# Key pieces first, and the output projection in two halves in the adapter bank

## The chip, the core and the metric

The kernel runs on one core of one Trainium2 chip. The metric is the device time of one execution in microseconds (us); lower is better. A core has five engines that work through their own instruction queues, each strictly in order, and wait for each other through semaphores: TensorE (PE, with PEld for its weight loads), VectorE (DVE), ScalarE (ACT), GpSimd (POOL) and SyncE (SP, which here only issues transfers). PSUM, where TensorE writes its results, has eight banks of 128 x 512 fp32.

## What is computed

A small transformer block over 8 entries of 128 tokens, width 128, in fp32. Cut to what matters here:

```python
# per batch entry b of 8: x[b] is 128 x 128
c  = cond(x, type)                      # mixture of expert and shared feed-forwards, gated
q, k, v = c @ Wq, c @ Wk, c @ Wv        # 128 x 1024 each: 16 heads of 64
att = softmax(q k^T / 8) @ v            # first attention, no mask
x2 = x + att @ Wo + bo                  # output projection, residual
u  = layernorm(x2 + adapter(x2, lang)) * gamma + beta
y  = layernorm(u) * ln1_w               # second attention: 16 heads of 8, causal
u2 = u + attention2(y) @ c_proj
z  = layernorm(u2) * ln2_w
out = x2 + u2 + moe(z)                  # top 2 of 8 experts
```

## The kernel before

After a first phase of feed-forwards (to about 57 us) the eight entries pass through a pipeline of steps, written out by hand. In step s, `at_step(s)` (line 238) names the entry in each stage: pn = s + 1 is projected to q, k and v; n1 = s has its scores and exponentials of the first attention; c1 = s - 1 has its probabilities transposed, multiplied with v and sent through the output projection; a = s - 2 passes the adapter, the layer norms and `project2`; n2 = s - 4 and c2 = s - 5 are the same two stages of the second attention; r = s - 6 is normed and routed; the expert pieces (`moe_in`, `moe_out`) fill steps 7 to 12. A step has four slots g = 0 to 3, one for each group of four heads, and an end. Step s begins with the first `transpose_probs(0, c1, 0)`: step 1 at 95.82 us, step 2 at 117.77, step 3 at 139.44, step 4 at 159.69, step 5 at 182.30, step 6 at 206.15, step 7 at 230.11, step 8 at 254.93. Step 0 begins with `score1` at 74.42.

On TensorE (loop at line 752), a slot runs `transpose_probs(0, c1, g)` (four heads), `score1(n1, g)` (line 582), in slot 0 the adapter's transpose, `project(pn, g)`, `values1(c1, g - 1)` (line 609), then the second attention's transposes, `score2` and `values2(c2, g - 1)` (line 674). Behind slot 3 the step's end runs, in this order: `values1(c1, 3)`, `values2(c2, 3)`, `project(pn, 4)`, `y_transpose(a)` (line 640), `output1(c1)` (line 618, eight matmuls), `z_transpose(r)` (line 690), `project2(a)` (lines 645 to 647), `project(pn, 5)`, `output2(c2)`, with pieces of the experts in steps 7 and later.

`project(b, j)` (line 549) makes one of six pieces, j = 0 to 5: the two halves of q, the two of k (line 566), the two of v (line 569). All six are written to the one bank `b_proj`, so a piece waits until the one before it is evacuated: q by ScalarE in slots 0 and 1 (`evac_q`, line 892), k by VectorE in slots 2 and 3 (`evac_k`, line 1084, two copies), v by ScalarE at the end (`evac_v`, line 899).

ScalarE, in a slot, copies the transposed probabilities of c1 (`evac_probs`, line 886), runs `exponentials(0, n1, g)` (line 877, four), then its `evac_q`, then the same two for the second attention. `exponentials` waits for the row maximum of VectorE (`rowmax`, line 1068), which waits for `score1`; since `score1` has one bank, `score1(n1, g + 1)` waits for the exponentials of g. VectorE, in a slot, runs the row maximum, in slot 0 the copy x2T, the `evac_k` of the slot, in slot 2 the adapter's norm, in slots 0 and 1 of step 2 and slot 0 of steps 3 and 4 a `combine` (lines 1030, 1032: the gated mixture of a later entry), in slot 2 `evac_o(c1, 0)` (line 1092, half of `values1`'s bank `b_out1` to `oT1`), in slot 1 the adapter's residual and variance, in slot 3 y. At the end it runs `evac_o(c1, 1)`, the copies oT2 and yT, x2 (line 1233, output plus residual), qk and v (lines 1242, 1246). GpSimd normalises the probabilities and splits q and k of the second attention.

The output projection is written over the first columns of `b_out1`, the bank of `values1`, so it waits for both `evac_o`, and the next step's `values1` waits for x2. `project2` is written to the adapter's bank, `b_adapt`. The y transpose goes to `b_adapt` too; `b_out2` holds `values2`, `output2`, the z transpose and the router's logits.

## Time and profile before

| | |
|---|---|
| Time, median of 3 runs | 370.59 us (369.1 to 371.54) |
| The profiled execution's own time | 369.03 us |
| Its span, first to last instruction | 367.1 us |
| TensorE busy | 331.1 us, 90% |
| VectorE busy | 204.5 us, 56% |
| ScalarE busy | 198.0 us, 54% |
| GpSimd busy | 116.6 us, 32% |
| Granted TensorE clock, mean | 0.991 of full speed |

In the rows below, times are microseconds from the span's start unless marked ns. A row of the timeline has the start, the duration, the engine, the line of the kernel, the operation, what it writes and reads, shapes and count; in brackets the idle time of that engine before it and what ended it. fp32 matmuls count twice, so eight records are four matmuls. The ends of matmuls are modelled: a row's duration can reach over the next one's start.

### The profile page before, as it was taken

How to read it: one execution, taken by the hardware profiler on the slowest of the kernel's cores; microseconds unless marked ns; L12 is line 12 of the kernel's file. 1: busy time of each engine (PE TensorE's matmuls, PEld its weight loads, DVE VectorE, ACT ScalarE, POOL GpSimd, SP SyncE). 2: the span in 40 equal slices, each digit the busy share in tenths (PEclk: the TensorE clock that was granted, in tenths of full speed). 3: DMA queues.
4: the chain of work that ended last, by engine and by line, in shares of the span. 5: the costliest groups of instructions: out<-in, count | busy, mean ns of one | idle time of the engine just before them, and what ended most of it. 6: DMA issues, size and time to landing. Idle time of an engine off the chain costs nothing.

```text
span 367.1 us, 7251 instructions
## 1 busy us (share of the span) xinstructions
PE 331.1 (90%) x2372; PEld 253.5 (69%) x2372; DVE 204.5 (56%) x604; ACT 198.0 (54%) x697; POOL 116.6 (32%) x171
## 2 busy tenths in 40 slices
PE   3999999999999879898898998989998889989896
PEld 2456966666797657586586886648677677867796
DVE  3612234624344774857549477686765856663543
ACT  1211123153654545457587586895748569867241
POOL 8000200011222144434645636665235434230100
PEclk9999999999999999999999999999999989999989
DMA  4994670520006011313041131321302132000000
GB/s 127 307 343 122 170 228 3 147 64 0 0 2 229 2 28 56 67 56 68 24 109 27 42 67 27 84 51 46 66 0 75 35 91 35 0 17 0 18 0 16
DMA packets 47657, 26.12 MB, mean 71 GB/s; under 512 B 22788, under 2 KB 44164, under 8 KB 47492
## 3 DMA queue, kind: packets, MB, share of 16 engines
q1 hardware_dynamic: 47188, 25.58, 25.9%
q8 instruction: 20, 0.33, 0.4%
q14 instruction: 17, 0.14, 0.1%
q10 hardware_dynamic: 432, 0.08, 0.1%
HBM read 21.97 MB, written 3.67 MB: 70 GB/s over the span
## 4 chain that ended last, share of the span: by engine, by line
PE 67%; DVE 14%; ACT 9%; issue 6%; DMA 1%; SPq 0%; DVEq 0%; ACTq 0%
PE bank L717 8%; PE bank L582 7%; PE bank L486 6%; PE bank L566 6%; PE bank L504 6%; PE bank L594 5%; PE bank L735 5%; PE bank L618 4%; PE bank L516 4%; PE bank L490 4%; PE bank L569 3%; ACT prob L877 3%; DVE negmax L1068 3%; DVE k L1084 2%; PE bank L609 2%
## 5 line engine op out<-in xcount | busy, mean ns | idle before, releaser
L1068 DVE TENSOR_REDUCE negmax<-bank 128x4 f32<-128x512 f32 x64 | 44.1, 690 | 40.8 <-PE bank L582 24.2
L411 POOL TENSOR_TENSOR prob<-prob,rinv 128x512 f32<-128x512 f32 x32 | 33.3, 1042 | 93.5 <-DVE rinv L1074 93.4
L877 ACT ACTIVATE prob<-bank,negmax 128x128 f32<-128x128 f32 x128 | 45.0, 364 | 25.5 <-DVE negmax L1068 25.5
L886 ACT ACTIVATE probT<-bank 128x512 f32<-128x512 f32 x64 | 37.8, 594 | 4.4 <-PE bank L594 4.2
L582 PE MATMUL bank<-k,q 128*128 128x256 f32 x128 | 34.1, 389 | 2.9 <-ACT prob L877 2.8
L717 PE MATMUL bank<-sT,hid_all 128*128 128x256 f32 x128 | 35.7, 417 | 0.3 <-ACT xTw L905 0.3
L735 PE MATMUL bank<-hid_all,xTw 128*128 128x128 f32 x256 | 35.1, 281 | 0.0
L905 ACT ACTIVATE xTw<-bank 128x512 f32<-128x512 f32 x32 | 19.0, 597 | 29.8 <-PE bank L717 25.7
L735 PEld LDWEIGHTS bank<-hid_all,xTw 128*128 128x128 f32 x256 | 31.9, 192 | 3.6 <-issue 2.4
L1002 DVE TENSOR_SCALAR hid_all<-bank 128x512 f32<-128x512 f32 x20 | 13.8, 692 | 34.2 <-PE bank L486 17.8
L1147 DVE SCALAR_TENSOR_TENSOR sT<-bank,wtok,sT 128x128 f32<-128x128 f32 x64 | 19.4, 345 | 18.8 <-PE bank L735 18.7
L717 PEld LDWEIGHTS bank<-sT,hid_all 128*128 128x128 f32 x128 | 24.4, 208 | 4.8 <-ACT xTw L905 1.7
L582 PEld LDWEIGHTS bank<-k,q 128*128 128x128 f32 x128 | 22.0, 190 | 8.2 <-ACT prob L877 5.0
L411 POOL TENSOR_TENSOR ew<-ew,rinv 128x512 f32<-128x512 f32 x16 | 16.7, 1044 | 31.0 <-DVE rinv L1074 31.0
L877 ACT ACTIVATE ew<-bank,negmax 128x128 f32<-128x128 f32 x64 | 22.7, 373 | 6.9 <-DVE negmax L1068 6.9
L877 ACT ACTIVATION_READ_ACCUMULATOR prob<-bank,negmax 128x1 f32 x128 | 25.9, 203 | 0.0
L877 ACT ACTIVATE sw<-bank,negmax 128x128 f32<-128x128 f32 x64 | 22.7, 379 | 5.1 <-DVE negmax L1068 5.1
L486 PE MATMUL bank<-xT,sw 128*128 128x512 f32 x48 | 24.7, 662 | 0.8 <-ACT hid_all L830 0.7
L830 ACT ACTIVATE hid_all<-bank 128x512 f32<-128x512 f32 x20 | 12.0, 599 | 23.0 <-PE bank L486 13.6
L899 ACT ACTIVATE v<-bank 128x512 f32<-128x512 f32 x16 | 9.6, 598 | 26.4 <-PE bank L569 26.4
L411 POOL TENSOR_TENSOR sw<-sw,rinv 128x512 f32<-128x512 f32 x16 | 16.7, 1044 | 22.0 <-DVE rinv L1074 21.9
L609 PE MATMUL bank<-probT,v 128*64 128x128 f32 x256 | 20.4, 284 | 3.5 <-DVE oT L1092 3.4
(149 smaller groups left out, 676.1 us busy)
## 6 DMA issues: line engine op xcount, KB each, us to landing
ew<-in_L_cond_expert_wi SPq DMA_DIRECT2D x8, 512.0 KB, 3.9
ew<-in_L_cond_expert_wo SPq DMA_DIRECT2D x8, 512.0 KB, 5.2
k_dram<-pieces SPq DMA_DIRECT2D x24, 96.0 KB, 1.7
ew<-q_dram SPq DMA_DIRECT2D x24, 96.0 KB
ew<-k_dram SPq DMA_DIRECT2D x24, 96.0 KB
hid_all<-in_L_ffn_w SPq DMA_DIRECT2D x1, 1024.0 KB, 4.9
sw<-in_L_cond_share_wi SPq DMA_DIRECT2D x3, 256.0 KB, 5.0
sw<-in_L_cond_share_wo SPq DMA_DIRECT2D x3, 256.0 KB, 5.6
```

Source lines behind the costliest of these rows:

```text
L411: g.tensor_tensor(part, part, rinv[t][b % 2][:, heads].unsqueeze(2).broadcast_to([P, HG, P]), ALU.mult).then_inc(norm_done[t], 1)
L486: last = mm(hidden_bank(n)[:, :], swi[:, i, j * P:(j + 1) * P], xT[:, grp * GB:(grp + 1) * GB, :], start=True, stop=True)
L504: last = mm(shared_bank(si)[:, :], swo[:, i, c, :], hid[n % 8][:, :], start=(c == 0), stop=(c == FC - 1))
L566: last = mm(b_proj[:, c * P:(c + 1) * P], w[:, ch * P:(ch + 1) * P], cT[:, b, :], start=True, stop=True)
L582: last = mm(b_score[0][:, c * 256:(c + 1) * 256], q1[b % 2][:, ch, :], k1[b % 2][:, ch, :, :], start=True, stop=True)
L609: last = mm(b_out1[odd * DH1:(odd + 1) * DH1, (ch % 4) * P:(ch % 4 + 1) * P], v1[b % 2][:, head * DH1:(head + 1) * DH1], probT[0][m % 2][: ...
L717: last = mm(hidden_moe(n)[:, c * GM * P:(c + 1) * GM * P], mw1[:, (e * MC + c) * P:(e * MC + c + 1) * P], zT[:, g * GM:(g + 1) * GM, :], s ...
L735: last = mm(moe_bank(k)[:, bb * P:(bb + 1) * P], hM[k % 4][:, (c * GM + bb) * P:(c * GM + bb + 1) * P], mw2[:, e * MC + c, :], start=(c == ...
L877: last = a_(prob[t][b % 2][:, head, :], shown, ACT.Exp, bias=negmax[t][b % 2][:, head:head + 1], accum_out=rowsum[t][b % 2][:, head:head + 1])
L886: a_(probT[t][m % 2][:, :, :], b_probT[t][:, :], ACT.Copy).then_inc(pT_done[t], 1)
L1068: v.tensor_reduce(negmax[t][b % 2][:, g * HG:(g + 1) * HG], shown[:, :].rearrange("p (h k) -> p h k", h=HG), AX.X, ALU.max, negate=True).t ...
L1147: last = v.scalar_tensor_tensor(acc[:, b, :], moe_bank(k)[:, bb * P:(bb + 1) * P], wtok[:, b, e:e + 1], acc[:, b, :], op0=ALU.mult, op1=AL ...
```

## The change

The pieces of the projection come in the order k, k, q, q, v, v: `evac_k` moves to slots 0 and 1 of VectorE, `evac_q` to slots 2 and 3 of ScalarE, still behind `exponentials(0, n1, g)`. The output projection is written to `b_adapt` and issued in two halves of four matmuls; the first needs only the first `evac_o`, x2 is made when both are done, and `values1` of the next step waits for the two `evac_o` alone. The y transpose goes to `b_out2`, columns 384 to 512. At the step's end TensorE runs `project(pn, 4)`, `values1(c1, 3)`, first output half, `values2(c2, 3)`, `y_transpose`, `project(pn, 5)`, second output half, then `z_transpose` and `project2`. New waits: `project2` for x2 of c1, the oT2 copy for the y transpose, `z_transpose` for the yT copy. `evac_v` may start two `values1` groups earlier than before. The diff, cut to its core:

```diff
 def project(b, j):
                 elif j in (1, 2):
-                    pe.wait_ge(qv_evac, 4 * b + j)
-                elif j in (3, 4):
-                    pe.wait_ge(k_evac, 2 * b + j - 2)
-                elif j == 5:
-                    pe.wait_ge(qv_evac, 4 * b + 3)
+                    pe.wait_ge(k_evac, 2 * b + j)
+                elif j:
+                    pe.wait_ge(qv_evac, 4 * b + j - 2)
-                    w = wq_s if j < 2 else wk_s
+                    w = wk_s if j < 2 else wq_s
 def values1(b, g):
                 if g == 0 and b:
-                    pe.wait_ge(x2_done, b)
+                    pe.wait_ge(oT_done, 2 * b)
-            def output1(b):
-                pe.wait_ge(ld_wo, 32)
-                pe.wait_ge(oT_done, 2 * b + 2)
-                for c in range(NCH):
-                    last = mm(b_out1[:, 0:D], oT1[:, c, :], wo_s[:, c, :], start=(c == 0), stop=(c == NCH - 1))
-                last.then_inc(wo_done, 1)
+            def output1(b, half):
+                pe.wait_ge(oT_done, 2 * b + 1 + half)
+                if half == 0:
+                    pe.wait_ge(ld_wo, 32)
+                    pe.wait_ge(expert_out, B)
+                    if b:
+                        pe.wait_ge(var_done, 2 * b - 1)
+                for c in range(half * NCH // 2, (half + 1) * NCH // 2):
+                    last = mm(b_adapt[:, 0:D], oT1[:, c, :], wo_s[:, c, :], start=(c == 0), stop=(c == NCH - 1))
+                if half:
+                    last.then_inc(wo_done, 1)
 def y_transpose(a):
-                nc.tensor.transpose(b_adapt[:, 384:512], y_s[:, :], ident[:, :]).then_inc(f1_mm, 1)
+                pe.wait_ge(gate_shift, 2)
+                nc.tensor.transpose(b_out2[:, 384:512], y_s[:, :], ident[:, :]).then_inc(f1_mm, 1)
 def project2(a):
                 pe.wait_ge(yT_done, a + 1)
+                pe.wait_ge(x2_done, min(a + 2, B))
 def z_transpose(b):
+                pe.wait_ge(yT_done, min(b + 5, B))
 TensorE, end of a step:
+                if pn is not None:
+                    project(pn, 4)
                 if c1 is not None:
                     values1(c1, NG - 1)
+                    output1(c1, 0)
                 if c2 is not None:
                     values2(c2, NG - 1)
-                if pn is not None:
-                    project(pn, 4)
                 if a is not None:
                     y_transpose(a)
+                if pn is not None:
+                    project(pn, 5)
                 if c1 is not None:
-                    output1(c1)
+                    output1(c1, 1)
                 moe(step, "a")
                 if r is not None:
                     z_transpose(r)
                 if a is not None:
                     project2(a)
-                if pn is not None:
-                    project(pn, 5)
 ScalarE:
 def evac_v(b, half):
-                    act.wait_ge(pv_done[0], NG * (b - 1))
+                    act.wait_ge(pv_done[0], NG * (b - 2) + 2 * half + 2)
                         exponentials(0, n1, g)
-                    if pn is not None and g < 2:
-                        evac_q(pn, g)
+                    if pn is not None and g >= 2:
+                        evac_q(pn, g - 2)
 VectorE:
-                    if pn is not None and g >= 2:
-                        evac_k(pn, g - 2)
+                    if pn is not None and g < 2:
+                        evac_k(pn, g)
                 if c2 is not None:
                     dve.wait_ge(pv_done[1], NG * (c2 + 1))
+                    if a is not None:
+                        dve.wait_ge(f1_mm, 5 * a + 4)
                     v.tensor_copy(oT2[:, :], b_out2[:, 0:P]).then_inc(oT2_done, 1)
-                    v.tensor_copy(yT[:, :], b_adapt[:, 384:512]).then_inc(yT_done, 1)
+                    v.tensor_copy(yT[:, :], b_out2[:, 384:512]).then_inc(yT_done, 1)
-                    v.tensor_tensor(x2[:, c1, :], b_out1[:, 0:D], xbo[:, c1, :], ALU.add).then_inc(x2_done, 1)
+                    v.tensor_tensor(x2[:, c1, :], b_adapt[:, 0:D], xbo[:, c1, :], ALU.add).then_inc(x2_done, 1)
```

The same reordering is made in the projection of entry 0 ahead of step 0, and `moe_in(5)`, which takes over `b_out1`, waits for the last `evac_o` in place of the last x2.

## Rows read from the trace of the kernel before

**Rows 1.** Page, part 1: busy us (share), instructions of each engine.

```profile
PE 331.1 (90%) x2372; PEld 253.5 (69%) x2372; DVE 204.5 (56%) x604; ACT 198.0 (54%) x697; POOL 116.6 (32%) x171
```

**Rows 2.** TensorE's waits, whole run: waiter, releaser, us, times, longest.

```profile
PE bank L609 <- DVE oT L1092: 3.4, 6, 1.0
PE bank L674 <- ACT probT L886: 2.5, 4, 0.7
PE bank L569 <- DVE k L1084: 2.5, 3, 1.0
PE bank L618 <- DVE oT L1092: 2.2, 5, 0.7
PE bank L640 <- DVE eT L1210: 1.6, 2, 0.9
```

**Rows 3.** Timeline, TensorE, end of step 3: start, us, what, idle before.

```profile
150.13 1.13 PE L582 MATMUL bank<-k,q 128*128 128x256 f32 x4 [0.26 <-ACT prob L877]
152.73 1.09 PE L609 MATMUL bank<-probT,v 128*64 128x128 f32 x16 [0.57 <-DVE oT L1092]
154.78 1.10 PE L569 MATMUL bank<-wv_s,cT 128*128 128x512 f32 x2 [0.95 <-DVE k L1084]
155.71 0.27 PE L640 MATMUL bank<-ident,eT 128*128 128x128 f32 x1
156.30 2.02 PE L618 MATMUL bank<-wo_s,oT 128*128 128x128 f32 x16 [0.31 <-DVE oT L1092]
158.16 0.39 PE L645 MATMUL bank<-yT,ca_s 128*128 128x128 f32 x2
159.69 0.60 PE L594 MATMUL bank<-ident,prob 128*128 128x128 f32 x4
```

**Rows 4.** Timeline: combines and row maxima in step 2, key copy in step 3.

```profile
122.79 0.29 DVE L1030 TENSOR_SCALAR cT<-eT,gl 128x128 f32<-128x128 f32 x1
...
124.16 0.68 DVE L1068 TENSOR_REDUCE negmax<-bank 128x4 f32<-128x512 f32 x1
...
125.14 1.83 DVE L1032 SCALAR_TENSOR_TENSOR cT<-sT,gl,cT 128x128 f32<-128x128 f32 x3
...
127.82 0.68 DVE L1068 TENSOR_REDUCE negmax<-bank 128x4 f32<-128x512 f32 x1
...
147.65 1.05 PE L566 MATMUL bank<-cT,wk_s 128*128 128x128 f32 x8
...
148.79 1.39 DVE L1084 COPY k<-bank 64x512 f32<-64x512 f32 x2 [0.17 <-issue]
```

**Rows 5.** Timeline, step 3, slots 0 and 1, and x2: links.

```profile
141.67 0.37 ACT L877 ACTIVATE prob<-bank,negmax 128x128 f32<-128x128 f32 x1 [0.94 <-DVE negmax L1068]
143.06 0.60 ACT L892 ACTIVATE q<-bank 128x512 f32<-128x512 f32 x1
143.23 1.13 PE L582 MATMUL bank<-k,q 128*128 128x256 f32 x4 [0.29 <-ACT prob L877]
144.40 0.69 DVE L1068 TENSOR_REDUCE negmax<-bank 128x4 f32<-128x512 f32 x1 [1.08 <-PE bank L582]
145.12 0.37 ACT L877 ACTIVATE prob<-bank,negmax 128x128 f32<-128x128 f32 x1 [0.77 <-DVE negmax L1068]
...
158.36 0.29 DVE L1233 TENSOR_TENSOR x<-bank,x_all 128x128 f32<-128x128 f32 x1 [2.01 <-PE bank L618]
```

**Rows 6.** Timeline, end of step 0: evacuation and piece it frees.

```profile
94.14 0.60 ACT L899 ACTIVATE v<-bank 128x512 f32<-128x512 f32 x1 [0.91 <-PE bank L569]
94.89 1.10 PE L569 MATMUL bank<-wv_s,cT 128*128 128x512 f32 x2 [0.78 <-ACT v L899]
```

**Rows 7.** Timeline: step 1's last exponentials, `project(2, 4)`; step 2's last score1.

```profile
111.55 0.37 ACT L877 ACTIVATE prob<-bank,negmax 128x128 f32<-128x128 f32 x1 [1.00 <-DVE negmax L1068]
113.31 1.10 PE L569 MATMUL bank<-wv_s,cT 128*128 128x512 f32 x2 [0.60 <-DVE k L1084]
...
130.09 1.13 PE L582 MATMUL bank<-k,q 128*128 128x256 f32 x4 [0.47 <-ACT prob L877]
```

More of the change, by code:

```diff
@@ L710, in moe_in @@
                 elif n == 5:
-                    pe.wait_ge(x2_done, B)
+                    pe.wait_ge(oT_done, 2 * B)
                 if e == 0:
@@ L888, in evac_q @@
             def evac_q(b, half):
-                act.wait_ge(proj_done, 6 * b + 1 + half)
+                act.wait_ge(proj_done, 6 * b + 3 + half)
                 if b >= 2:
@@ L912, in _ @@
             for j in range(6):
-                if j < 2:
-                    evac_q(0, j)
+                if j in (2, 3):
+                    evac_q(0, j - 2)
                 elif j >= 4:
@@ L1078, in evac_k @@
                 dve.wait_ge(pad_done, 2)
-                dve.wait_ge(proj_done, 6 * b + 3 + half)
+                dve.wait_ge(proj_done, 6 * b + 1 + half)
                 if b >= 2:
@@ L1155, in _ @@
             for j in range(6):
-                if j in (2, 3):
-                    evac_k(0, j - 2)
+                if j < 2:
+                    evac_k(0, j)
                 if j in up_in_projection:
```

## Prediction, made before the changed kernel had run

> **What bounds the kernel now.** I read the page's first part, then TensorE's waits, then the timeline of one step on TensorE, ScalarE and VectorE. The page: TensorE is busy for 90% of the span [rows 1]; the reader is to see that no other engine comes near. The change neither adds nor drops a matmul, so it can move the time only through TensorE's idle stretches, and it gains where a wait goes and loses where one comes. TensorE's waits [rows 2] show the candidates: the values product waits for `evac_o` (3.4 us, 6 times), values of the second attention for its evacuated probabilities (2.5), `project(pn, 4)` for the key copy (2.5, 3 times), the output projection for `evac_o` (2.2, 5 times), the y transpose for y (1.6, twice). 12.2 us in all: that is the ceiling of the purpose, 3.3% of the span.
>
> Step 3 [rows 3] shows the pattern of a step's end: values(2) and (3) at 152.73 after a wait, `project(pn, 4)` at 154.78 after a wait for the key copy, y transpose, the output projection at 156.30 after a wait, `project2`, `project(pn, 5)`, next step at 159.69. A wait costs more than the idle printed: `project(pn, 4)` is drawn 1.10 us long, yet its successor starts 0.93 later, and that overlap of 0.17 is lost wherever the successor waits. I add 0.1 us per wait, since shorter pieces overlap less.
>
> **What the change removes.** (a) `evac_k` leaves VectorE's slots 2 and 3, so `evac_o(c1, 0)` behind it comes 1.4 us sooner (one copy pair is 1.39 us [rows 4]) than the values product needs it. All of the 3.4 us goes but the wait of step 7, which has no projection, about 0.8: 2.6 in 5 waits. (b) The three waits for the key copy: 2.5. (c) The second attention's values now stand behind the first output half (half of 156.30 to 158.16 [rows 3], 0.93), which covers three waits of 0.7 of the 2.5: 2.1. (d) The output projection waits for `evac_o(c1, 1)` only at its second half. Between the two stand 0.93 of first half and, in steps 1 to 6, about 0.9 of `project(pn, 5)` (as 154.78 to 155.71); in step 8 only the values and the y transpose, still enough; in step 7 VectorE itself is late and about 0.4 stays: 1.8 in 4 waits. (e) The longer of the two y waits, in step 4, 0.9. Together 2.5 + 2.6 + 2.1 + 1.8 + 0.9 = 9.9 us in 16 waits, and with 0.1 for each 11.5 us.
>
> **What it adds at `project(pn, 4)`.** It now waits for `evac_q(pn, 1)`, which ScalarE runs in slot 3 behind `exponentials(0, n1, 3)`. Step 3 shows each link [rows 5]: from score1's start to the row maximum 1.17 (143.23 to 144.40), to the exponentials 0.72 (145.12), from the first exponential to the q evacuation 1.39 (141.67 to 143.06), and from an evacuation's start to the piece it frees 0.75 (94.14 to 94.89 [rows 6]). So the piece cannot start before score1(3) + 4.03. TensorE itself is free for it after one project piece and values(2): 152.73 - 150.13 - 0.57 idle + half of 1.09 = 2.57 after score1(3). The wait is 4.03 - 2.57 = 1.46 us, and queued behind it are values(3), the output half that was meant as filler, and everything to the step's end; nothing on TensorE can pass. With score1(3) 0.42 later (below), step 3 starts `project(pn, 4)` at 150.55 + 4.03 = 154.6 against 154.78 before: its old wait is only exchanged. Step 1, from its exponentials at 111.55 [rows 7]: 111.55 + 1.39 + 0.75 = 113.69, while TensorE is free at 113.31 - 0.60 - 0.54 = 112.17: 1.5. Step 2 again 1.45, step 4 about 1.6 (there score2(3) comes between, but ScalarE has also `evac_probs` in front). In steps 5 and 6 the second attention's work (transposes, score2, values) lies between and covers all but an estimated 0.15 each. Sum 6.3 us. Bounds: nothing, if the evacuation always came in time, and 1.6 in each of the six steps, 9.6; I take the middle one because it is four times the same chain of measured links.
>
> **What it adds at `project2`.** Output and `project2` now share the adapter bank, so `project2` waits for x2. VectorE starts x2 0.20 after the output projection's successor could start (158.16 to 158.36 [rows 3, 5]) and takes 0.29; TensorE restarts 0.15 after the operation that releases it ends (94.14 + 0.60 to 94.89 [rows 6]). 0.64 us, in steps 2 to 7 (in step 8 `moe_out` lies between), less 0.1 in steps 6 and 7 where `z_transpose` fills: 3.6. Before, x2 was needed only by the next step and cost nothing. Bounds: 0.49 without the restart, and 0.9, the longest output wait with its overlap: 2.9 to 5.4.
>
> **What it adds on VectorE in slots 0 and 1.** `evac_k` arrives there 1.14 after its piece starts and takes 1.43 with the gap (147.65, 148.79 [rows 4]). In steps 0, 1, 5 and 6 VectorE waits for TensorE there anyway, and that cover hides it. In steps 2, 3 and 4 `combine` (1.37, 122.79 to 124.16) stands behind it, and behind that the next row maximum, its exponentials and the next score1. Step 3: copy 141.99 to 143.42, combine to 144.82, row maximum 0.42 late, and so are score1(2) and (3). Step 2 has both a combine and the residual's variance in slot 1, and its row maximum at 127.82 follows VectorE work directly already; slot 0's copy is mostly swallowed by a wait for the gate's exponential there (I take a quarter as left, 0.35), slot 1's costs its 1.43 less some 0.5, since the combine there ran slow (1.83 for three of its four operations at 125.14, against 1.37 for all four of the other) and I take it as not slow again later. 1.25 late in all: score1(3) goes from 130.09 [rows 7] to about 131.34. Step 4 by the same reckoning 0.9. Sum 2.6 us. Bounds: nothing (all swallowed), and 2 x 1.43 in each of three steps, 8.6; the value is near the low end because row maxima in step 3 wait for TensorE half a microsecond or more.
>
> **Edits costed at nothing or nearly.** y in the second output bank: oT2's copy waits for the y transpose, which follows the values at once; only step 9's z transpose, which now waits for yT as well, loses one small copy, 0.25 (x2's add is 0.29). `evac_v`'s and values(0)'s earlier releases lie behind work in order. Step 0 has a wait more and a ReLU sooner; I let them cancel. No DMA moves: SP's and GpSimd's queues keep their order, and qk comes at the same distance from `project2`. If x2's wait were covered, `project2` would be bound by yT, done long before.
>
> **Sum.** Added 6.3 + 3.6 + 2.6 + 0.25 = 12.75; removed 11.5; net +1.2 us. The profiled execution took 369.03 us for a span of 367.1: 368.3 of span, 370.2 of its own time. Its time lies 1.6 below the median of the runs shown, 370.59, from which I forecast 371.8 us. My measure of no change is 1%, 3.7 us, about what the spread of the three runs (2.4 us) lets one tell.
>
> **Rivals.**
> 1. Faster: the wait for q never stands. If the relief of VectorE in slots 2 and 3 brings the last row maximum, and with it `evac_q(pn, 1)`, in front of TensorE, 6.3 us fall away: 365.5 us. For it speaks that rows 2 blame VectorE for most waits; against it the chain of 4.03 us against 2.57, each link measured where VectorE was idle. It is decided at a wait of about 0.4 instead of 1.5 in steps 1 to 4: below that the change is faster by over 1%. A rule points this way: the Trainium skill, Perfetto Trace Analysis, Optimizing Tensor Performance, Matmuls, has independent groups rotate through different PSUM banks so that one group's evacuation overlaps the next one's matmuls. The output projection now does so; were the rule's overlap to reach the projection too, the sum would be this rival's. By that rule the six pieces, which still share one bank, should show the evacuation between them, and the trace agrees: 0.78 us idle before 94.89 [rows 6]. Chance 0.12.
> 2. Slower: VectorE's queue in slots 0 and 1. If each of steps 3 to 6 loses one full copy pair (1.43) in front of a row maximum, that is 5.7 in place of the 1.3 taken for steps 3 and 4: 376.2 us. For it: a row maximum cannot pass the copy, and score1 waits for the exponentials at 143.23 already. Against: in steps 5 and 6 score2 and the second transposes give TensorE other work. It decides from 2.5 us above my sum, two full copies. Chance 0.16.
> 3. The x2 wait costs nothing, because VectorE's add comes sooner than the rows say: 371.8 - 3.6 = 368.2 us, within 1%. Against it: no work lies between output and `project2` in steps 2 to 5. Chance 0.08.
> 4. The forecast: waits exchanged, 371.8 us, chance 0.64; its own range, from the bounds of x2 and half of those of the queue, 369 to 374.5.
>
> **Numbers.** Faster by over 1%: rival 1 and a little of the forecast's edge, 0.13. Slower by over 1%: rival 2 and 0.05 of the forecast, 0.21. Within: 0.66. The range goes down by half of the q wait and the low end of x2 (-3.2, -0.7, and 0.5 of the queue) to 367.4, and up two full copies to 375.0; outside are most of rival 1 and half of rival 2.
>
> **What would show it.** Right: `project(pn, 4)` (line of the v pieces) waiting for ScalarE's q evacuation, some 1.3 us printed, in steps 1 to 4; `project2` waiting for x2 six times, near 0.5 each; the values product's waits for oT down to one; the key copies gone from the waits; TensorE's busy time unchanged. Wrong: no wait for q (rival 1), or score1's waits for the exponentials well above 4 us (rival 2), or TensorE's own work taking longer.

## The result, and the profile after

The changed kernel takes 375.79 us, median of 21 runs (370.52 to 380.61), against 370.21 us (368.19 to 374.38, 21 runs) for the kernel before on the same chip: ratio 1.0094, 95% interval 1.0067 to 1.0121, so 370.21 x 1.0094 = 373.7 us, or 3.5 us more. (The ratio leaves out every execution over 1.5% above the fastest of its kernel, 10 of the 21 of the changed kernel and 1 of the 21 of the kernel before, which is why the medians lie further apart, 5.6 us; the profiled execution below, 377.42 us for a span of 375.5, is one of the ten, and the second profile of the same kernel, "the changed kernel once more" in the experiments, is not.)

First the page's busy line, then TensorE's waits over the whole run (waiter, releaser, us in total, times, longest).

```profile
PE 334.2 (89%) x2356; PEld 254.3 (68%) x2372; DVE 211.3 (56%) x604; ACT 199.1 (53%) x697; POOL 116.7 (31%) x171
```

```profile
PE bank L567 <- ACT q L899: 8.2, 7, 1.9
...
PE bank L580 <- ACT prob L884: 4.9, 9, 1.5
...
PE bank L650 <- DVE x L1242: 2.6, 6, 0.5
...
PE bank L607 <- DVE oT L1099: 0.8, 1, 0.8
...
PE bank L644 <- DVE eT L1217: 0.7, 1, 0.7
...
PE bank L679 <- ACT probT L893: 0.4, 1, 0.4
...
PE bank L620 <- DVE oT L1099: 0.2, 1, 0.2
```

Against [rows 2], by name as the line numbers have shifted (L567 is a v piece, L580 score1, L607 `values1`, L620 the output projection, L644 the y transpose, L650 `project2`, L679 `values2`): the key copy's 2.5 us are gone, `values1` waits 0.8 for `evac_o` where it waited 3.4, the second attention's values 0.4 (2.5), the output projection 0.2 (2.2), the y transpose 0.7 (1.6). That is 10.1 us removed. In their place stand three lines: 8.2 us for `evac_q`, which was no line before, 2.6 for x2, which was none either, and score1's wait for the exponentials, 4.9 us in 9 where the same view of the kernel before has 2.8 in 6.

The end of step 3, in the same view as [rows 3], from the first profile, with the two rows each of VectorE and ScalarE that lead to the new wait:

```profile
157.24 1.13 PE L580 MATMUL bank<-k,q 128*128 128x256 f32 x4 [0.26 <-ACT prob L884]
...
158.00 0.69 DVE L1099 COPY oT<-bank 128x512 f32<-128x512 f32 x1
...
158.61 0.68 DVE L1075 TENSOR_REDUCE negmax<-bank 128x4 f32<-128x512 f32 x1
...
159.20 0.66 PE L607 MATMUL bank<-probT,v 128*64 128x128 f32 x8
...
159.32 0.37 ACT L884 ACTIVATE prob<-bank,negmax 128x128 f32<-128x128 f32 x1 [1.16 <-DVE negmax L1075]
...
160.71 0.61 ACT L899 ACTIVATE q<-bank 128x512 f32<-128x512 f32 x1
...
161.46 1.10 PE L567 MATMUL bank<-wv_s,cT 128*128 128x512 f32 x2 [1.61 <-ACT q L899]
...
162.49 0.66 PE L607 MATMUL bank<-probT,v 128*64 128x128 f32 x8
...
163.07 1.16 PE L620 MATMUL bank<-wo_s,oT 128*128 128x128 f32 x8
...
164.07 0.27 PE L644 MATMUL bank<-ident,eT 128*128 128x128 f32 x1
...
164.18 1.02 PE L567 MATMUL bank<-wv_s,cT 128*128 128x512 f32 x2
...
165.04 1.05 PE L620 MATMUL bank<-wo_s,oT 128*128 128x128 f32 x8
...
166.57 0.46 PE L650 MATMUL bank<-yT,ca_s 128*128 128x128 f32 x2 [0.47 <-DVE x L1242]
```

The reader is to see one gap in front of everything: from 159.86 to 161.46 TensorE stands before `project(pn, 4)`, while `values1(c1, 3)` and an output half, both ready, are queued behind it. From 162.49 to the second half nothing waits any more; then x2 opens a second gap. Behind score1 this stretch has three waits in [rows 3] (0.57, 0.95 and 0.31 us); here it has two, of 1.61 and 0.47.

### The profile page after: what moved, and what is told of

It reads as the page before. It is cut to its first block, busy times and chain, and to the rows that moved or that the text cites. A ratio compares the mean times of both kernels' runs of the same rounds, so it can differ in the third digit from the quotient of the medians.

```text
span 375.5 us, 7256 instructions
## 1 busy us (share of the span) xinstructions
PE 334.2 (89%) x2356; PEld 254.3 (68%) x2372; DVE 211.3 (56%) x604; ACT 199.1 (53%) x697; POOL 116.7 (31%) x171
## 4 chain that ended last, share of the span: by engine, by line
PE 63%; DVE 18%; ACT 11%; issue 6%; DMA 1%; POOL 0%; ACTq 0%; DVEq 0%
PE bank L723 7%; PE bank L486 6%; PE bank L741 6%; PE bank L504 5%; PE bank L580 5%; PE bank L567 4%; PE bank L592 4%; DVE negmax L1075 4%; PE bank L620 4%; PE bank L516 4%; ACT prob L884 4%; PE bank L564 4%; PE bank L490 3%; PE bank L607 3%; DVE eT L1107 2%
## 5 line engine op out<-in xcount | busy, mean ns | idle before, releaser
L580 PE MATMUL bank<-k,q 128*128 128x256 f32 x128 | 34.1, 389 | 4.9 <-ACT prob L884 4.9
L723 PE MATMUL bank<-sT,hid_all 128*128 128x256 f32 x128 | 34.8, 409 | 0.3 <-ACT xTw L912 0.3
L580 PEld LDWEIGHTS bank<-k,q 128*128 128x128 f32 x128 | 22.0, 190 | 10.7 <-ACT prob L884 7.5
L567 PE MATMUL bank<-wv_s,cT 128*128 128x512 f32 x32 | 17.8, 639 | 9.8 <-ACT q L899 8.2
L1091 DVE COPY k<-bank 64x512 f32<-64x512 f32 x32 | 21.9, 686 | 3.1 <-PE bank L564 1.5
```

Of the source, the lines that this page charges most:

```text
L567: last = mm(b_proj[:, :], cT[:, b, :], wv_s[:, half * 512:(half + 1) * 512], start=True, stop=True)
L580: last = mm(b_score[0][:, c * 256:(c + 1) * 256], q1[b % 2][:, ch, :], k1[b % 2][:, ch, :, :], start=True, stop=True)
L723: last = mm(hidden_moe(n)[:, c * GM * P:(c + 1) * GM * P], mw1[:, (e * MC + c) * P:(e * MC + c + 1) * P], zT[:, g * GM:(g + 1) * GM, :], s ...
L1091: last = v.tensor_copy(k1[b % 2][rows, 4 * half:4 * half + 4, odd, :], b_proj[rows, :].rearrange("p (c k) -> p c k", c=4))
```

## The experiments

Time ratios are to the kernel before, run beside each kernel on the same chip. Beside the ratio I use the length of steps 0 to 6 in the profile, from the first score1 of step 0 to that of step 7. What lies ahead of step 0 varies by itself: it begins at 76.36 us in the first profile of the changed kernel and at 73.53 in the second. The two starts, and their difference:

| kernel | step 0 | step 7 | steps 0 to 6 | ratio (95%) |
|---|---|---|---|---|
| before | 74.42 | 230.55 | 156.13 | 1 |
| the changed kernel again | 73.53 | 235.27 | 161.74 | 1.0065 (1.0018 to 1.0112) |
| order only | 74.44 | 229.02 | 154.58 | 0.9918 (0.9880 to 0.9957) |
| step's end only | 74.15 | 236.06 | 161.91 | 1.0105 (1.0048 to 1.0163) |
| q first | 76.31 | 231.26 | 154.95 | 0.9945 (0.9911 to 0.9980) |
| fifth piece late | 73.18 | 231.07 | 157.89 | 1.0048 (1.0027 to 1.0070) |
| sixth piece late | 75.93 | 235.93 | 160.00 | 1.0063 (1.0040 to 1.0087) |
| q first, sixth late | 76.20 | 227.16 | 150.96 | 0.9841 (0.9818 to 0.9865) |
| both late | 75.20 | 225.38 | 150.18 | 0.9817 (0.9789 to 0.9846) |
| both late, old order | 76.29 | 227.57 | 151.28 | 0.9899 (0.9860 to 0.9939) |
| both late, q first | 74.98 | 223.84 | 148.86 | 0.9754 (0.9717 to 0.9792) |

Where the granted clock falls within these steps they are longer by it, and so a row with a fall can't be set beside one without: it fell there once each in "q first", "sixth piece late" and "q first, sixth late", twice in "step's end only", and in no other profile of this table. One such fall is priced next, at 1.61 us. ("The changed kernel again" is its second profile; "fifth piece" is `project(pn, 4)`, "sixth" `project(pn, 5)`, "late" is behind an output half.)

**The changed kernel once more.** No edit.

> The changed kernel unchanged, beside the kernel before on the same chip. Theory Q (the wait of project(pn, 4) for evac_q is the main loss): the waits on ScalarE's q are again near 8 us in 7, and those of score1 for the exponentials near 5 us. Theory V (VectorE's queue in slots 0 and 1 is the main loss) expects the same lines. Time ratio to the kernel before 1.007 to 1.012 by both. Theory C (a fall of the granted clock at the end of step 2, behind the q wait, is a part of the loss): TensorE's granted clock is at half again in the stretch behind the q wait of step 2; if it is not, and the time is yet about 1% longer, C falls.

Measured 374.91 us (12 runs) against 370.44, ratio 1.0065, and the same waits to the tenth (q 8.2 in 7, score1 4.9, x2 2.6). The clock was not the same. Here are the stretches around the q wait of step 2, by windows (stretch and its us, then busy us of PE, PEld, DVE, ACT and POOL, then the granted clock, the DMA share and GB/s), first of the profile above:

```profile
135.00:138.60 3.60, 1.75 (x18) 1.38 (x17) 2.90 (x8) 2.06 (x10) 1.94 (x3) 1.00 0.13 29
138.60:142.80 4.20, 4.19 (x19) 2.37 (x20) 0.69 (x1) 0.60 (x1) 0.71 (x1) 0.59 0.15 36
```

and of the second profile, where the same wait ends at 135.75:

```profile
132.00:135.70 3.70, 1.90 (x18) 1.48 (x17) 3.05 (x8) 2.20 (x10) 1.90 (x3) 1.00 0.14 27
135.70:139.90 4.20, 4.15 (x27) 2.78 (x28) 0.98 (x2) 0.97 (x2) 0.74 (x1) 1.00 0.14 37
```

In the first the clock is at half (1.2 of 2.4 GHz) for most of the 4.2 us behind the wait, in the second it is not. Step 2 took 25.32 us (121.16 to 146.48) in the one and 23.71 in the other, 1.61 apart. So the wait may be followed by a fall, and need not be. In the second profile the granted clock is 1.00 in all of steps 0 to 6, as in the kernel before, and they are still 5.6 us longer; and over all executions of this comparison the mean granted clock is no lower for the changed kernel (0.989 in 12 against 0.988 in 29). So theory C is not what makes it slower.

**The order of projections alone.** In the kernel before; the output projection stays whole and in its old bank.

```diff
-                    w = wq_s if j < 2 else wk_s
+                    w = wk_s if j < 2 else wq_s
-                    if pn is not None and g < 2:
-                        evac_q(pn, g)
+                    if pn is not None and g >= 2:
+                        evac_q(pn, g - 2)
```

(and `evac_k` to slots 0 and 1, with the waits renumbered.)

> The kernel before with one part of the change: keys, queries, values in this order, their copies in the new slots; output projection whole, in its old bank, and the old order of the step's end. project(pn, 4) stands behind values(3) here, 0.58 later than in the changed kernel, so theory Q expects q waits of 0.9 in place of 1.5 in steps 1 to 4 (3.5 us), the key copy's 2.5 and most of the values product's wait for evac_o (2.6) gone, and VectorE's 2.6 added: -5.1 + 3.5 + 2.6 = +1 us, ratio 1.000 to 1.006. Theory V: the score1 waits grow by as much as in the changed kernel, and the loss is here: ratio 1.007 to 1.012.

Measured 367.92 us, ratio 0.9918: this part of the change is a gain. The waits:

```profile
PE bank L567 <- ACT q L890: 5.0, 5, 1.4
PE bank L580 <- ACT prob L875: 4.9, 9, 1.5
...
PE bank L616 <- DVE oT L1090: 1.1, 2, 0.7
```

score1's waits are those of the changed kernel to the tenth, so theory V's mechanism is wholly here, and the kernel is faster all the same: V's 2.1 us are a term of the sum, but not what turns the gain into a loss. I had expected a small loss, with 3.5 us of q waits where 5.0 came, and had left out that the output's and the y transpose's waits shrink too (2.2 to 1.1 and, in the same view, 1.6 to 0.7). The size of the gain is less sure than its sign: steps 0 to 6, with the clock at 1.00 in both profiles, are 1.55 us shorter, the ratio says 3.0, and four of the 12 executions ran at a mean granted clock of 1.00, where none of the 29 beside them is above 0.991. So a part of the 3.0 may be the clock's.

**The step's end alone.** The changed kernel with queries, keys, values and the copies in their old slots.

> The changed kernel with the old order of projections (queries, keys, values) and the copies in their old slots; the output halves in the adapter bank and the new order of the step's end stay. project(pn, 4) now stands in front of values(3) and waits for VectorE's second key copy, which ends later than TensorE comes. Theory Q (what hurts is that the piece was put where its bank is not yet free): the wait for the key copy grows from 2.5 us in 3 to some 6 us in 6 or 7, project2 waits for x2 about 0.5 six times, so ratio 1.006 to 1.015. Theory V: VectorE's slots 0 and 1 are as before, score1's waits stay near 2.8 us, and the time is within 1 us of the kernel before plus the 3 us of x2: ratio 1.002 to 1.010, near the low end.

Measured 374.92 us, ratio 1.0105.

```profile
PE bank L569 <- DVE k L1093: 4.4, 4, 1.4
PE bank L609 <- DVE oT L1101: 3.5, 6, 1.0
PE bank L582 <- ACT prob L886: 2.8, 6, 1.2
...
PE bank L652 <- DVE x L1244: 2.6, 6, 0.5
```

```profile
PE 336.4 (90%) x2356; PEld 257.0 (69%) x2372; DVE 205.9 (55%) x604; ACT 197.8 (53%) x697; POOL 116.5 (31%) x171
```

The new end is slower with the old order too. In front of `values1(c1, 3)` the fifth piece meets a bank not yet evacuated, and 2.5 us of waits for the key copy become 4.4 (I had expected some 6). But the waits are not the whole of this loss: TensorE idles for 36.6 us of its span (373.0 less 336.4), against 36.0 before (367.1 less 331.1), so the waits that came are about as long as those that went, and TensorE is busy for 5.3 us more. The granted clock is 0.93 in steps 2 and 4 of this profile, which are 3.8 us longer than before; the five steps with the clock at 1.00 in both are 2.0 us longer together. And four of the six executions have a mean of 0.977, where the 29 beside them lie at 0.982 to 0.991. How much of the 1.05% is the new end's own and how much the clock's stays open.

**The evacuation of q first.** In the changed kernel, slot 3 of ScalarE only:

```diff
+                    if pn is not None and g == 3:
+                        evac_q(pn, 1)
                     if n1 is not None:
                         exponentials(0, n1, g)
-                    if pn is not None and g >= 2:
-                        evac_q(pn, g - 2)
+                    if pn is not None and g == 2:
+                        evac_q(pn, 0)
```

> One edit: in slot 3 ScalarE evacuates q's second half in front of the exponentials, not behind them. Theory Q: the evacuation then starts about 2.15 us after score1(3) (piece ends at 0.95 + 1.0, and 0.15 to start) and frees the bank 0.75 later, at 2.9 against TensorE's 2.57; so a wait of 0.3 in steps 1 to 4 and none in 5 and 6, some 6 us less than the changed kernel's 8.2 with overlaps, ratio to the kernel before 0.990 to 0.996. Theory V: the q wait goes too, but the time goes down by less than 2 us, ratio 1.003 to 1.009, because the next step's first transposes or score1 wait that much longer. Theory C: no clock fall in step 2 once the wait is gone.

Measured 369.4 us, ratio 0.9945, as theory Q has it. The q wait of 1.6 to 1.9 us is now 0.19 in step 3:

```profile
155.09 1.10 PE L567 MATMUL bank<-wv_s,cT 128*128 128x512 f32 x2 [0.19 <-ACT q L899]
```

Steps 0 to 6 are 6.79 us shorter (161.74 to 154.95), although in this profile the clock fell in step 2: not behind the q wait, which is gone, but behind the wait of score1 of 1.52 us, from 128.5. So the fall that C expected to go with the q wait came without it.

**The sixth piece late.** In the changed kernel:

```diff
-                if pn is not None:
-                    project(pn, 5)
                 if c1 is not None:
                     output1(c1, 1)
                 moe(step, "a")
                 if r is not None:
                     z_transpose(r)
+                if pn is not None:
+                    project(pn, 5)
```

> The changed kernel with project(pn, 5) put behind the second output half and the z transpose, in front of project2. Theory X (project2 waits for x2 because nothing lies between it and the output): the six x2 waits (2.6 us printed, 3.2 to 3.6 with the overlaps) go, the q wait stays at 8 us, ratio to the kernel before 0.997 to 1.001. Rival: the second output half, now without the filler, waits for evac_o instead, and little is gained (ratio 1.003 or more).

Measured 372.57 us, ratio 1.0063: a miss by the time, and in the rival's range. The rival's mechanism did not come: the output projection waits 0.2 us for `evac_o` as before, and the x2 waits go from 2.6 us in 6 to 0.4 in 1 (step 7, which has no projection), as X has it. The end of step 3, output half and the piece behind it:

```profile
161.46 1.06 PE L620 MATMUL bank<-wo_s,oT 128*128 128x128 f32 x8
162.35 1.02 PE L567 MATMUL bank<-wv_s,cT 128*128 128x512 f32 x2
```

The output half's successor starts 0.89 after it, where with the x2 wait it was 1.53 (165.04 to 166.57): 0.64 us a step. Steps 2 and 3 are 0.68 and 0.71 shorter than in the second profile of the changed kernel. Not all of what is missing from the ratio is explained: in this profile the clock fell in step 4, which took 24.32 against 23.48, and the changed kernel's own ratio is uncertain by half a per cent.

**Q first and the sixth piece late.** Both edits.

> The evacuation of q in front of the exponentials in slot 3 and project(pn, 5) behind the second output half, together. If q's wait and x2's wait are two terms that add up, this is 3.2 to 3.6 us below the kernel with the first edit alone (0.9945): ratio 0.984 to 0.987. If freeing one only shifts the loss to the next wait, the ratio stays above 0.990.

Measured 364.55 us, ratio 0.9841, in the range for two terms that add up: steps 0 to 6 are 4.0 us shorter than in "q first", with a fall of the clock in step 2 in both.

**Both pieces late.** The sixth as above, and the fifth:

```diff
-                if pn is not None:
-                    project(pn, 4)
                 if c1 is not None:
                     values1(c1, NG - 1)
                     output1(c1, 0)
+                if pn is not None:
+                    project(pn, 4)
```

> The changed kernel with project(pn, 4) behind values(3) and the first output half, and project(pn, 5) behind the second output half and the z transpose; ScalarE and VectorE as in the changed kernel. Theory Q: values(3) and the half (0.58 + 0.93 us) cover the q chain (1.46) in steps 1 to 4, so q waits fall from 8.2 to under 1.5 us, x2's six go, and the time falls by 9 to 11 us from the changed kernel: ratio 0.979 to 0.985. Rival (the waits are only pushed on: ScalarE is late for values(3) or VectorE for the output half): values or output wait 3 us or more, ratio above 0.990.

Measured 363.21 us, ratio 0.9817. The end of step 3:

```profile
152.53 1.09 PE L607 MATMUL bank<-probT,v 128*64 128x128 f32 x16
153.55 1.16 PE L620 MATMUL bank<-wo_s,oT 128*128 128x128 f32 x8
154.79 1.10 PE L567 MATMUL bank<-wv_s,cT 128*128 128x512 f32 x2
155.72 0.27 PE L644 MATMUL bank<-ident,eT 128*128 128x128 f32 x1
155.83 1.06 PE L620 MATMUL bank<-wo_s,oT 128*128 128x128 f32 x8
156.72 1.03 PE L567 MATMUL bank<-wv_s,cT 128*128 128x512 f32 x2
157.59 0.38 PE L650 MATMUL bank<-yT,ca_s 128*128 128x128 f32 x2
```

Same matmuls, same banks; between two pieces of the projection there is always an output half, and no row carries a wait. In the whole run 0.6 us of q waits are left of 8.2, and 0.4 of x2 waits of 2.6. The fifth piece still comes 1.24 behind the first half, where 0.99 is the pace.

**The fifth piece late alone.** The sixth stays where the change put it.

> The changed kernel with project(pn, 4) alone behind values(3) and the first output half; project(pn, 5) stays in front of the second half. Theory Q: the q waits go (8.2 us to under 1.5), but project(pn, 5) now has only values and the y transpose between itself and project(pn, 4), so it waits for the evacuation of v, about 0.7 in steps 0 to 4, 3 us in all, and x2's 2.6 stay: some 5 us below the changed kernel, ratio 0.993 to 0.998. Rival (waits only pushed on): ratio above 1.002.

Measured 370.94 us, ratio 1.0048; the q waits fall from 8.2 to 0.6 us, and what I named as the price came at that price: the waits for v grow from 1.6 us in 2 to 4.7 in 8, one of them, of 0.67, in step 3:

```profile
157.14 1.10 PE L567 MATMUL bank<-wv_s,cT 128*128 128x512 f32 x2 [0.67 <-ACT v L906]
```

The steps are 3.85 us shorter, not 5, and the ratio is above my range: 0.993 to 0.998 was a miss, and 1.0048 lies where the rival, waits only pushed on, had it. By the waits 3.1 of the 7.6 us are pushed on; the clock may have a part in the rest (last section), which no run here settles.

**Both late, old order.** Queries, keys, values with the mended end.

> The old order of projections (queries, keys, values) with the output halves in the adapter bank and both late pieces where the last experiments put them: project(pn, 4) behind values(3) and the first half, project(pn, 5) behind the second half and the z transpose. If the order of projections is worth little once the step's end covers the copies, the values product waits 3.4 us for evac_o, score1 only 2.8 for the exponentials, the key copy costs nothing, and the ratio is 0.980 to 0.986, as with the new order (0.9817). If the order itself brings the gain, the ratio is above 0.988.

Measured 365.56 us, ratio 0.9899, above the range of the first reading and inside the second. The order is worth something by itself (0.9817 against 0.9899, though the intervals nearly touch); in the profile it is 1.1 us of steps (151.28 against 150.18), where `values1` waits 3.4 us for `evac_o` in place of 0.8, and score1 2.8 in place of 4.9. The 2 us that the ratio has beyond this are not explained.

**Both late and q first.**

> Both pieces late, and in slot 3 ScalarE evacuates q's second half in front of the exponentials. q's wait is covered already, so only what the edit saved at score1 (waits of 3.6 in place of 4.9 us) can come on top: ratio 0.977 to 0.981. If it is nothing, or the exponentials come late for the next step's transposes: 0.981 to 0.985.

Measured 360.08 us, ratio 0.9754: 9.3 us below the kernel before, the fastest of all, and below both of my ranges. My reason was wrong: score1's waits are 4.9 us as before (the 3.6 of "q first" belonged to the fall of the clock in its step 2, where a slower TensorE came late to a wait). What the edit saves is the rest in front of the fifth piece (0.6 us of q waits printed in "both late", none here): in step 3 it now starts 1.00 behind the first half. The steps are 1.32 us shorter.

```profile
152.27 1.16 PE L620 MATMUL bank<-wo_s,oT 128*128 128x128 f32 x8
153.27 1.02 PE L567 MATMUL bank<-wv_s,cT 128*128 128x512 f32 x2
```

**The key copy behind combine.** In the changed kernel, VectorE's slots 0 and 1:

```diff
-                    if pn is not None and g < 2:
-                        evac_k(pn, g)
 ...
                     if slot in combine_in_slot:
                         combine(combine_in_slot[slot])
+                    if pn is not None and g < 2:
+                        evac_k(pn, g)
```

> The changed kernel with the key copy of slots 0 and 1 behind combine on VectorE, not in front of rowmax of the second attention and combine. My sum has 2.6 us for the copy's delay of the row maxima in steps 2 to 4: if the place in the queue is what costs, score1's waits fall from 4.9 to about 3 us and the time by some 2 us, ratio 1.000 to 1.004. If the copy's work costs wherever it stands in these slots (the row maximum of the next slot stands behind both), the waits and the ratio stay as in the changed kernel, 1.005 to 1.010.

Measured 389.25 us, ratio 1.0527 (1.0483 to 1.0571): neither. I had not asked who waits for the copy when it is late.

```profile
PE bank L564 <- DVE k L1091: 9.4, 10, 2.5
PE bank L567 <- ACT q L899: 9.2, 7, 1.8
...
PE bank L580 <- ACT prob L884: 1.5, 5, 0.4
```

score1's waits fall from 4.9 to 1.5, but the next pieces of the projection then wait 9.4 us for their bank. Since TensorE so comes later to score1, the fall of 3.4 us does not price the copy's place by itself. A part of the 5.3% is the clock's: its mean is 0.969 to 0.982 in the six executions. The copy stands in the right place of the two.

**Work in the wait.** Ten more matmuls, whose result nothing reads:

```diff
                 if pn is not None:
+                    if step in (2, 3, 4):
+                        pe.wait_ge(gate_shift, 2)
+                        for i in range(10):
+                            mm(b_out2[:, 256:384], ident[:, :], ident[:, :], start=True, stop=True)
                     project(pn, 4)
```

> The changed kernel with ten extra matmuls of 128x128 in front of project(pn, 4) in steps 2, 3 and 4, into a part of the second output bank that nothing reads; about 1.3 us of work each time, inside q waits of 1.86, 1.61 and 1.84 us, so q waits fall to about 0.5 there. Theory C (the idle stretch in front of project(pn, 4) in step 2 is what brings the fall of the granted clock behind it, which costs 1.7 us where it comes): no execution has that fall, the profiled one shows 1.00 there, and the runs move to the higher clock; ratio to the kernel before 1.003 to 1.006. Rival: the falls come wherever they come, and the extra work changes nothing or costs a little: ratio as the changed kernel's, 1.0065 to 1.010, runs at the same clocks as before.

Measured 375.31 us, ratio 1.0156 (1.0118 to 1.0194). Step 2 on TensorE:

```profile
128.08 1.35 PE L580 MATMUL bank<-k,q 128*128 128x256 f32 x4 [1.52 <-ACT prob L888]
129.22 1.92 PE L564 MATMUL bank<-cT,wq_s 128*128 128x128 f32 x8
...
135.11 2.50 PE L795 MATMUL bank<-ident 128*128 128x128 f32 x20
137.45 1.02 PE L567 MATMUL bank<-wv_s,cT 128*128 128x512 f32 x2
```

The work took 2.34 us, not 1.3, more than the wait it was to fill; the q waits of steps 2 to 4 are gone (2.9 us in 4 are left of 8.2 in 7). And the clock fell in step 2 anyway, this time behind score1's wait, so that a projection piece of 1.05 us took 1.92. As a test of C this is inconclusive; as a remedy it costs.

## Why the prediction was right or wrong

The forecast was 371.8 us, 1.2 more than before. Measured are 3.5 more by the ratio, 373.7 us, inside the range of 367.4 to 375.0 and, by the interval (0.7 to 1.2% slower), on the edge between "within 1%" and slower. The direction and the mechanism were right; the loss is about three times the forecast one. That the time lies in the range is in part luck, as the median of all 21 executions, 375.79 us, does not. (Two full copies above the forecast are 374.7 us, not 375.0; nothing hangs on it.) By its steps:

**Removed.** 9.9 us of printed waits were to go in five groups, 10.1 went, each group within 0.2. What would happen to the old waits was read rightly.

**The wait at `project(pn, 4)`: mis-sized.** It was priced at 6.3 us; it is 8.2 printed, and 8.8 with the overlaps lost (values(2) at 159.20 would have let TensorE go on 0.58 later, at 159.78, so step 3 lost 1.68 and not 1.61; I take 0.08 for each of the seven). The mechanism was right, and "q first" shows it: moving one evacuation takes 6.8 us from the steps, though the clock fell in them. Two links of the step failed. First, "each link measured where VectorE was idle" was the weakness of the chain: in step 3 the last row maximum starts 1.37 behind score1, not 1.17, because `evac_o(c1, 0)` runs until then (158.00 to 158.61). In step 2 it starts 1.61 behind (134.14 to 135.75), again behind `evac_o`, and the wait is 1.86 where 1.45 was priced. Second, in steps 5 and 6, "the second attention's work ... lies between and covers all but an estimated 0.15 each". It was 0.63 printed each. I counted that work as cover on TensorE and not as a queue on ScalarE. (The remainder is 0.2 us in step 0, and 0.24 more than priced in step 4.) Step 5 of the first profile, from score1(3) on:

```profile
203.95 1.03 PE L580 MATMUL bank<-k,q 128*128 128x256 f32 x4
...
204.45 0.37 ACT L884 ACTIVATE sw<-bank,negmax 128x128 f32<-128x128 f32 x1 [0.54 <-DVE negmax L1075]
...
205.84 0.60 ACT L893 ACTIVATE probT<-bank 128x512 f32<-128x512 f32 x1
...
206.31 0.39 ACT L884 ACTIVATE prob<-bank,negmax 128x128 f32<-128x128 f32 x1
...
207.69 0.64 ACT L899 ACTIVATE q<-bank 128x512 f32<-128x512 f32 x1
...
208.47 1.10 PE L567 MATMUL bank<-wv_s,cT 128*128 128x512 f32 x2 [0.63 <-ACT q L899]
```

The first attention's exponentials start 2.36 behind score1 and not 1.89, since ScalarE must first finish the second attention's (204.45 to 205.84) and a copy of its own queue. The chain is 4.52, not 4.03, and TensorE's cover is not enough.

**The wait at `project2`.** 0.64 us was priced, 0.64 is what the rows show (1.53 less 0.89), in steps 2 to 5, and a little less in 6 and 7. The price was right.

**VectorE's slots 0 and 1.** 2.6 us priced, 2.1 more in score1's printed waits. The size was right.

**Left out.** The first output half takes 0.99 to 1.09 to its successor and the second 0.89, together more than the 1.86 of the whole one: about 0.5 us. The terms now give 8.8 + 3.5 + 2.1 + 0.2 (z transpose) + 0.5 - 11.7 = +3.4 us; 11.7 is 10.1 with the prediction's 0.1 for each of its 16 waits. That this is near the ratio's 3.5 proves little, since the spans of the two profiles differ by 4.9 us (367.1 and 372.0): -0.9 ahead of step 0, +5.6 in steps 0 to 6, and +0.2 from step 7 to the end (136.55 and 136.73 us). In the last part the granted clock is 0.98 before and 0.96 in the second profile, so it is not compared at one clock.

In steps 0 to 6, where the clock is 1.00 in both, TensorE idles for 3.9 us more (12.9 to 16.8) and is busy for 1.7 us more (143.2 to 144.9). So two sentences of the prediction failed: the time moved not "only through TensorE's idle stretches", and "TensorE's busy time unchanged" did not come. Split output halves and lost overlaps are of this kind, but the terms above have less than 1 us net for them; what the rest is stays open.

**The rivals.** The q wait never standing (1) is refuted by 8.2 us. VectorE's queue in steps 3 to 6 (2): in the second profile score1 waits 0.28, 0.35 and 0.26 in step 3 (0.5 in all before), 0.6 in all in step 4 (none before) and not at all in steps 5 and 6, so no full copy pair is lost there, and "order only", which has the same queue, is faster than before. The sign that the prediction named for it, score1's waits "well above 4 us", could not tell it from the forecast: the forecast's own 2.6 on top of the 2.8 of the kernel before is 5.4, and 4.9 came. The free x2 (3) is refuted by 0.64. As to the rule on banks of the Trainium skill (Perfetto Trace Analysis, Optimizing Tensor Performance, Matmuls), that independent groups rotate through different PSUM banks: the output projection got its bank by the change, and "step's end only", which has it, is slower by 1.05%, if in part by the clock; "both late" keeps all six pieces in one bank and is 1.83% faster than before, because other banks' matmuls now stand between them. Here the place in the order decided more than the bank.

What the prediction did not ask is whether the two halves of the change have one sign. They don't: by the ratios the order gains 0.8% and the new end loses 1%, in both cases with a share of the clock that is not settled (in the steps at a clock of 1.00, 1.55 us gained and 2.0 lost), and with the pieces behind the halves instead of in front the same end gains.

## What to carry to other kernels

A piece of work put in as filler helps only if all that it waits for is done at that moment; else, in an in-order queue, it holds up the ready work it was to cover. So ask of each moved instruction which copy frees its bank, on which engine, and what stands in that engine's queue in the same slot; cover counted on one engine is a queue on another. Two pieces that share a bank belong on either side of work that uses another.

## What was not expected of the hardware

The granted clock falls in short stretches, at other places in other executions. In the first profile of the changed kernel it fell to 1.2 GHz at 138.8 us, behind 1.86 us of idle TensorE and, shortly before, 1.30 more; in the second, with the same waits, it stayed at 2.4 GHz there; in "q first" and in "work in the wait" it fell behind score1's wait of 1.52 us. The Trainium skill (TensorE: Matmul & The Clock Gate, A second HAM failure mode: psum-queue depth-cycling) tells of a kernel whose clock swings because TensorE idles briefly and often between groups of matmuls, and the trace agrees as far as it goes: seven falls within steps 0 to 6 each began less than 1 us behind a wait of TensorE (six of 1.39 to 1.86 us, one of 0.56 with one of 1.00 before it). With the key copy late there are two more, one 0.9 us behind a wait of 2.48, one in the middle of a wait of 1.85. The same waits also stand in profiles without a fall, so what decides between them stays open. Most falls lie behind step 7, where I did not look at what stands in front of them; the kernel before has two there (granted clock 0.57 from 293 to 297 us and from 348 to 352).

The size of it is what matters for measuring. One execution of "fifth piece late" ran at a mean granted clock of 1.00 and took 366.43 us; twelve others at 0.986 took 369.8 to 372.81 us. That is 0.9 to 1.7% between executions of one kernel, as much as the change itself, and not all of it the clock's, as the twelve spread over 3 us at one clock. So a single profile can't tell these kernels apart by their time. The waits tell more: in the two profiles of the changed kernel they agree to the tenth, though a fall can shift them too (score1's 3.6 us for 4.9 in "q first").

A second spread lies in front of all steps. VectorE's first small operation, a cast of 128x8 numbers, took 3.87 us in the first profile of the changed kernel and 2.29 in the second; why is not settled here.
